# Four gated cross-attention layers on one core: the second layer's feed-forward chain 64 heads later, and the first layer's feed-forward and variances rearranged

### Which function is being tuned?

```
x = x + tanh(g_xattn[0]) * attention0(ctx, layernorm(x))   # 16 heads, context normalised, keys = context + tokens
x = x + tanh(g_ffn[0])   * feed0(layernorm(x))             # squared ReLU, shared (64 wide) + 8 routed experts, 2 best
x = x + tanh(g_xattn[1]) * attention1(layernorm(x), ctx)   # 16 heads of 8, probabilities times a given matrix
x = x + tanh(g_ffn[1])   * feed1(layernorm(x))             # x, h rounded to FP4 in blocks of 16, SiLU gate, width 352
x = x + tanh(g_xattn[2]) * attention2(layernorm(x), ctx)   # 16 heads of 8, bias and mask
x = x + tanh(g_ffn[2])   * feed2(layernorm(x))             # 32 experts, 8 chosen, + shared
x = x + tanh(g_xattn[3]) * attention3(ctx, ctx, layernorm(x))
x = x + tanh(g_ffn[3])   * feed3(layernorm(x))             # 8 experts, 2 chosen, capacity 512
```

### What does the change do?

In the heads stage every part of the feed-forward chain comes DELAY = 64 steps later, with the copies dealt to ScalarE in the steps where it now runs; SyncE stores the next layer's query immediately before it loads it. The first unit's queries are loaded after two of the four stacks, from the long stage, and TensorE issues its first scores ahead of its wait for the cleared banks. In attention 0 the variances are taken in chunks 0 to 2 of round 1, and GpSimd's inverse deviation after its sixth addition of that round instead of at the start of the next. Feed-forward 0 uses the routine of layers 2 and 3: hidden values on the partitions, 400 tokens in the columns, the gates turned, stored, and loaded back spread over partitions; the opening of the heads stage moved there. The old routine is gone.

```diff
@@ class Heads
+    DELAY = 4 * NH
...
@@ open_stacks
-        for j in range(4):
+        for j in range(2):
             self.stack_dma(sp, 0, j)
-        sp.wait_ge(self.bias_ready, 1)
-        self.load_mask(sp, 1)
-        sp.wait_ge(self.open_full, 9)
-        self.load_group_matrix(sp, 1)
...
@@ queries
-                sp.wait_ge(self.q_stored, 48)
-                self.load_q(sp, 0)
...
         def shares(s):
-            if s < B * H and s % H in (0, 8, 10):
+            if self.DELAY <= s - H < self.DELAY + (B + 2) * H and s % H in ((0, 8, 10) if s < B * H else (0, 2, 4, 8, 10)):
                 return "ava"
             return "vav" if s % 2 == 0 else "ava"
         def tail(s, offset):
-            u, rest = divmod(s - offset, H)
+            u, rest = divmod(s - offset - self.DELAY, H)
...
             for what, offset in (("T", 13), ("A", 14), ("U", 15), ("H", 20), ("F", 21), ("S", 29), ("Q", 35)):
-                extras[(u + 1) * H + offset].append((what, u))
+                extras[(u + 1) * H + self.DELAY + offset].append((what, u))
...
+                    sp.wait_ge(self.q_stored, 48)
+                    self.load_q(sp, 0)
+                    for j in range(2, 4):
+                        self.stack_dma(sp, 0, j)
+                    sp.wait_ge(bias_ready, 1)
+                    self.load_mask(sp, 1)
+                    sp.wait_ge(self.open_full, 9)
+                    self.load_group_matrix(sp, 1)
                     self.store_q(sp)
...
                         if n + 1 >= B:
+                            store_next_q(n + 1 - B)
                             sp.wait_ge(q2_stored, 48 * (n + 2 - B))
                         self.load_q(sp, n + 1)
-                        if 0 <= n - 3 < B:
-                            store_next_q(n - 3)
...
-                    pe.wait_ge(ready, 1)
                     for s in range(NS + TAIL):
                         if s < NS:
                             scores(s)
+                        if s == 0:
+                            pe.wait_ge(ready, 1)
...
-LN_AT0 = [{10: (0, 4), 11: (4, 8), 12: (8, 12)}, {10: (0, 4), 11: (4, 8), 12: (8, 12)},
+LN_AT0 = [{10: (0, 4), 11: (4, 8), 12: (8, 12)}, {0: (0, 4), 1: (4, 8), 2: (8, 12)},
...
@@ attention0, GpSimd
                     if n < B - 1 and j == 2:
-                        rstd(n + 1)
                         side(n + 1)
...
                         add(k - 1, c)
+                        if n < B - 1 and j == 1 and c == 6:
+                            rstd(n + 1)
...
-def ffn(nc, K, kind, XT, units, width, rows, down, gates=None, side="left", opening=None):
...
-def ffn_columns(nc, K, kind, XT, gates, wa, wg, down, n_units, per, side="left"):
+def ffn_columns(nc, K, kind, XT, gates, wa, wg, down, n_units, per, side="left", last=P, opening=None):
+    act_fn, rows = ACT.Silu if wg else ACT.Relu, [P] * (n_units - 1) + [last]
...
@@ ffn_columns, SyncE: store gT, load G, and then
+                if opening:
+                    opening.open_stacks(sp)
...
@@ ffn_columns, TensorE
+                        i_ = nc.tensor.matmul(a_ps[i % 2][0:rows[u], 0:cols], wa(u), XT[:, x * cols:(x + 1) * cols],
+                                              start=True, stop=True)
+                        if wg:
...
+                        i_.then_inc(up_full, 1)
...
@@ ffn_columns, VectorE
+                if opening:
+                    opening.open_split(dve, range(8, 12))
                 for i in range(steps):
...
+                    hi, a = h[i % NHID][0:r, :], sg[i % 2][0:r, :]
+                    v.tensor_tensor(hi, a, g_ps[i % 2][0:r, 0:cols] if wg else a, ALU.mult).then_inc(h_ready, 1)
...
-            ffn(nc, K, 0, XT, [(up[:, 0:512], None, 0, 512, (0, 8)), (up[:, 512:576], None, 512, 64, None)], 576,
-                [P] * 4 + [64], down, gates, "right", heads)
+            ffn_columns(nc, K, 0, XT, gates, lambda u: up[:, u * P:min((u + 1) * P, 576)], None,
+                        lambda u: down[0:64 if u == 4 else P, u, :], 5, 1, "right", 64, heads)
```

More of the change, by code:

```diff
@@ L2018, in _ @@
                     link(v.tensor_tensor(gates[:], sc[:], sel[:], ALU.mult))
-def ffn(nc, K, kind, XT, units, width, rows, down, gates=None, side="left", opening=None):
[L2029 to L2135, removed]
-                    for u, (_, wg, c0, n, e) in enumerate(units):
-                        dve.wait_ge(act_ready, load_no * NU + (u + 1))
-                        hu = h[nxt][:, c0:c0 + n]
-                        v.tensor_tensor(hu, sg[u % 2][:, 0:n], sg[u % 2][:, 0:n] if wg is None else g_ps[u % 2][0:T, 0:n],
-                                        ALU.mult).then_inc(h_ready, 1)
-                        if e is not None:
-                            dve.wait_ge(h_ready, load_no * NU + (u + 1))
-                            ne = e[1] - e[0]
-                            w = gates[:, b, e[0]:e[1]].rearrange("t (e a) -> t e a", a=1).broadcast_to([T, ne, n // ne])
-                            hv = hu.rearrange("t (e f) -> t e f", e=ne)
-                            v.tensor_tensor(hv, hv, w, ALU.mult).then_inc(h_gated, 1)
-                for n, t in enumerate(t_ps):
-                    v.memset(t[:], 0.0).then_inc(x_done, 1)
-                dve.wait_ge(x_done, 2)
-                v.memset(sg[0][:, 0:1], 0.0).then_inc(ready, 1)
-                if opening:
-                    opening.open_split(dve, range(8, 12))
-                products(0, 0, 0)
-                with dve.Fori(0, B // 2) as i:
-                    for par in range(2):
-                        n = i * 2 + par
-                        products(n + 1, (n + 1) % B, 1 - par)
-                        empty(dve, v.tensor_copy, n, "v", dve_out)
-                        dve.wait_ge(out_full, n + 1)
-                        v.scalar_tensor_tensor(out=X[:, n, :], in0=out_ps[0:T, 0:D], scalar=gate, in1=X[:, n, :],
-                                               op0=ALU.mult, op1=ALU.add).then_inc(x_done, 1)
@@ L2177, in ffn_columns @@
         oT = s.sb("oT", [P, B * T])
-        a_ps, g_ps, o_ps, t_ps = s.banks("a", 2), s.banks("g", 2), s.banks("o", 2), s.banks("t", 2)
+        a_ps, o_ps, t_ps = s.banks("a", 2), s.banks("o", 2), s.banks("t", 2)
+        g_ps = s.banks("g", 2) if wg else None
         t_full, gT_ready, stored = s.sem("gates_turned"), s.sem("gT_ready"), s.sem("gates_stored")
@@ L2195, in _ @@
                         sp.dma_start(G[u % NS_][64 * x:64 * x + 64, :], src).then_inc(loaded[u % NS_], 16)
+                if opening:
+                    opening.open_stacks(sp)
+            if opening:
+                @block.gpsimd
+                def _(pool):
+                    opening.open_pool(pool)
             @block.tensor
@@ L2207, in _ @@
                             pe.wait_ge(act_ready, i - 1)
-                        nc.tensor.matmul(a_ps[i % 2][:, 0:cols], wa(u), XT[:, x * cols:(x + 1) * cols], start=True, stop=True)
-                        if i >= 2:
-                            pe.wait_ge(h_ready, i - 1)
-                        nc.tensor.matmul(g_ps[i % 2][:, 0:cols], wg(u), XT[:, x * cols:(x + 1) * cols], start=True,
-                                         stop=True).then_inc(up_full, 1)
+                        i_ = nc.tensor.matmul(a_ps[i % 2][0:rows[u], 0:cols], wa(u), XT[:, x * cols:(x + 1) * cols],
+                                              start=True, stop=True)
+                        if wg:
+                            if i >= 2:
+                                pe.wait_ge(h_ready, i - 1)
+                            i_ = nc.tensor.matmul(g_ps[i % 2][0:rows[u], 0:cols], wg(u), XT[:, x * cols:(x + 1) * cols],
+                                                  start=True, stop=True)
+                        i_.then_inc(up_full, 1)
                     if i >= 2:
@@ L2218, in _ @@
                             pe.wait_ge(h_ready, i - 1)
-                        nc.tensor.matmul(o_ps[x][:, 0:cols], down(u), h[(i - 2) % NHID][:], start=(u == 0),
+                        nc.tensor.matmul(o_ps[x][:, 0:cols], down(u), h[(i - 2) % NHID][0:rows[u], :], start=(u == 0),
                                          stop=(u == n_units - 1)).then_inc(down_done, 1)
@@ L2236, in _ @@
                         act.wait_ge(h_ready, i - 1)
-                    nc.scalar.activation(sg[i % 2][:], a_ps[i % 2][:, 0:cols], ACT.Silu).then_inc(act_ready, 1)
+                    r = rows[i // 2]
+                    nc.scalar.activation(sg[i % 2][0:r, :], a_ps[i % 2][0:r, 0:cols], act_fn).then_inc(act_ready, 1)
                 for x in range(2):
@@ L2249, in _ @@
                         dve.wait_ge(down_done, i - NHID + 1)
-                    hi = h[i % NHID][:]
-                    v.tensor_tensor(hi, sg[i % 2][:], g_ps[i % 2][:, 0:cols], ALU.mult).then_inc(h_ready, 1)
+                    r = rows[u]
+                    hi, a = h[i % NHID][0:r, :], sg[i % 2][0:r, :]
```

(1 more changed line is left out.)

### What did one profiled run look like?

The page is one execution under the profiler, slowest core; times in us unless marked ns, Lnnn a source line. Parts: engine busy times, 40 slices in busy tenths (PEclk is TensorE's granted clock), DMA queues, the critical chain, the costliest instruction groups (busy, mean ns, idle before and its releaser), DMA issues. The chain is left out here.

```text
span 2114.7 us, 40016 instructions
## 1 busy us (share of the span) xinstructions
PE 1861.7 (88%) x15076; PEld 1318.6 (62%) x15076; DVE 1559.6 (74%) x2959; ACT 1212.9 (57%) x2017; POOL 971.2 (46%) x961
## 2 busy tenths in 40 slices
PE   3289999999999998769999999989989999778758
PEld 3246665666656564448677777767778888644444
DVE  3368777787787874568789999988988888655345
ACT  0156566565666563348666777767767777522322
POOL 1137667576676665137556766673324331000000
PEclk7589999999999999879789999999999999889979
DMA  1200000000000000455444444544444445033623
GB/s 52 78 27 29 15 15 15 14 17 14 28 15 15 1 1 22 134 44 126 115 125 109 105 104 93 119 104 111 111 111 107 107 128 131 2 88 91 153 77 90
DMA packets 85465, 150.38 MB, mean 71 GB/s; under 512 B 26560, under 2 KB 62672, under 8 KB 80540
## 3 DMA queue, kind: packets, MB, share of 16 engines
q1 hardware_dynamic: 80950, 128.83, 25.2%
q10 hardware_dynamic: 4326, 19.02, 3.3%
HBM read 119.94 MB, written 27.88 MB: 70 GB/s over the span
## 5 line engine op out<-in xcount | busy, mean ns | idle before, releaser
L1048 DVE CUSTOM_DVE_ANT_0 attn_prob<-attn_score,heads_bias 100x1444 f32<-100x1444 f32 x256 | 424.2, 1657 | 103.5 <-PE attn_score L843 101.1
L971 ACT ACTIVATE attn_prob<-attn_prob,attn_nmax 100x1444 f32<-100x1444 f32 x256 | 384.2, 1501 | 146.7 <-DVE attn_nmax L1048 139.8
L1366 POOL TENSOR_TENSOR attn_acc<-attn_acc,attn_z 121x400 f32<-121x400 f32 (+2 forms) x352 | 366.3, 1041 | 68.0 <-ACT attn_z L1529 19.9
L853 PEld LDWEIGHTS attn_ring<-k_ident,attn_prob 100*121 100x121 f32 (+1 forms) x3072 | 377.2, 192 | 27.3 <-issue 6.3
L1522 ACT ACTIVATE attn_z<-attn_score,attn_bias 121x400 f32<-121x400 f32 (+2 forms) x416 | 246.6, 593 | 228.5 <-PE attn_score L1403 225.6
L853 PE MATMUL attn_ring<-k_ident,attn_prob 100*121 100x100 f32 (+1 forms) x3072 | 376.2, 274 | 0.1
L1414 PE MATMUL attn_av<-attn_z,attn_V 121*128 121x400 f32 (+2 forms) x832 | 354.1, 511 | 0.0
L1403 PE MATMUL attn_score<-attn_Q,attn_kT 128*121 128x400 f32 (+2 forms) x832 | 351.0, 505 | 3.3 <-DVE attn_rm L1591 3.2
L1591 DVE SCALAR_TENSOR_TENSOR attn_rm<-attn_score,attn_bias,attn_rm 121x400 f32<-121x400 f32 (+2 forms) x384 | 242.4, 631 | 125.3 <-ACT attn_z L1522 121.7
L784 POOL TENSOR_TENSOR attn_pT<-attn_pT,heads_GT 121x400 f32<-121x400 f32 x216 | 221.3, 1042 | 148.6 <-ACT attn_pT L964 148.4
L964 ACT COPY attn_pT<-attn_ring 121x400 f32<-121x400 f32 x408 | 198.3, 490 | 97.4 <-PE attn_ring L853 85.2
(11 more groups left out here) (425 smaller groups left out, 2483.3 us busy)
## 6 DMA issues: line engine op xcount, KB each, us to landing
heads_stack<-keyparts SPq DMA_DIRECT2D x192, 270.8 KB
keyparts<-heads_kparts SPq DMA_DIRECT2D x16, 1083.0 KB, 5.3
ffn_G<-gates SPq DMA_DIRECT2D x56, 200.0 KB, 3.6
heads_keys<-ctxT ACTq DMA_DIRECT2D x14, 722.0 KB, 7.9
ctxT<-attn_ctxT SPq DMA_DIRECT2D x8, 722.0 KB, 3.3
attn_kT<-ctxT SPq DMA_DIRECT2D x8, 722.0 KB, 9.9
attn_ctx<-in_ctx SPq DMA_DIRECT2D x8, 665.5 KB
attn_V<-in_ctx SPq DMA_DIRECT2D x8, 665.5 KB
```

The costliest lines, as they stand in the source:

```text
L853: i_ = nc.tensor.transpose(ps[0:kc, x * T:(x + 1) * T], prob[:, s % NP, c0:c0 + kc], ident[0:T, 0:T])
L971: nc.scalar.activation(p, p, ACT.Exp, bias=nmax[:, n % 2, h_:h_ + 1], scale=-1.0, accum_out=den[:, n % 2, h_:h_ + 1]).then_inc(prob_ready, 1)
L1048: v.tensor_tensor_reduce(prob[:, s % NP, :], s_ps[0:T, 0:S2], bias[n % 2][:], 1.0, FLT_MAX, ALU.add, ALU.min, nmax[:, n % 2, h_:h_ + 1]).t ...
L1366: nc.gpsimd.tensor_tensor(a[0:kc, :], a[0:kc, :], zz[0:kc, c, :], ALU.add).then_inc(summed, 1)
```

### How long did it take before?

| what | value |
|---|---|
| time, median of 3 | 2118.95 us (2115.16 to 2120.36) |
| profiled execution | 2116.41 us, its span 2114.7 us |
| TensorE matmul busy | 1861.7 us, 88% |
| VectorE busy | 1559.6 us, 74% |
| ScalarE busy | 1212.9 us, 57% |
| GpSimd busy | 971.2 us, 46% |
| mean granted TensorE clock | 0.928 |
| TensorE in 200 to 300 us (attention 0) | 98.34 of 100 us busy, clock 1.00 |
| VectorE in attention 0, idle before its normalised values (line 1648) for GpSimd | 25.3 us in 7 waits |
| feed-forward 0 | 862.1 us (first clearing) to 904.8 us (last update of X) |
| heads stage, first and last scores | 923.3 us and 1814.5 us |

### Faster or slower?

The kernel now needs 3.3% less time.

| | before | after |
|---|---|---|
| median of 4 runs each | 2117.05 us (2113.48 to 2120.36) | 2047.68 us (2043.12 to 2053.07) |
| ratio | 1 | 0.9674, 95% interval 0.9640 to 0.9708 |
| span of the profiled execution | 2114.7 us | 2049.5 us |
| mean granted TensorE clock | 0.928 | 0.938 |

What follows compares the result with a forecast made beforehand. Three stages, each with its own limit: nearly full TensorE in attention 0, token turns in feed-forward 0, the chain's cost per head in the heads stage. 12 + 15 + 1 + 16 = 44 us off 2118.95 gives 2075 us, range 2052 to 2096.

Steps and rivals of the forecast that it cites:

- The chain's move, forecast 16 us: Heads stage: chain costs 1.0 us a head in layer two, 0.6 in three; 26 us at best, 16 taken.
- the discount of 10 us: Heads stage: part of the 26 us at best is lost, so 16 us was taken.
- first ground: Heads stage: second-layer windows without the chain rise to 3.7 us a head, so part of the 26 us is lost.
- second ground: Heads stage: the third layer takes more copies to ScalarE, so part of the 26 us is lost.
- Attention 0, forecast 12 us: First layer's attention: earlier variances and inverse deviations end TensorE's 14.3 us of stops for late maxima; about 12 us off.
- Feed-forward 0, forecast 15 us: First layer's feed-forward: in columns, with gates through DRAM, it ends near 888 us instead of 904.8 us; 15 us off.
- The first scores, forecast 1 us earlier: Heads stage's start: two stacks fewer and queries before the rest avoid a wait; perhaps 1 us more.
- The slower outcome: Heads stage: third layer pays 1.0 us more per chained head, second saves nothing, late queries delay stacks; 2155 us, chance 0.02.

### Why the forecast fell short

The forecast was 2075 us, 44 us less than before, with 2052 us as the low end of the range; the kernel takes 2047.7 us, 69 us less. The mechanisms that it named were there, but two terms of its sum were too small. For the move of the feed-forward chain (one sequence's normalisation, rounding and products, run between the heads of a later unit; a unit is the 16 heads of one sequence) it struck 10 of 26 us off, for a reason that the trace refutes. For attention 0 it counted TensorE's waits and put the clock behind them at nothing.

**Main cause of the gain in the long stage.** Several of the chain's VectorE operations are held up beside GpSimd's work in SBUF, above all beside the weighting of the probabilities, which only the second layer has. In each of units 1 to 7, the second layer's chained ones, one product of 0.29 us with two operands in SBUF took 3.2 to 3.35 us. In six of them it ended with the last of three GpSimd operations in a row. TensorE waited 2.8 to 3.2 us for it, and its clock then went to half (1.2 of 2.4 GHz), for 20.4 us the first time and for 6.8 us each after that. Such a unit takes 61.4 us (the first two 62.0 and 66.2 us), a free one 50.2 us. In the third layer, where GpSimd is busy 20 instead of 42 us per unit, a chained unit takes 54.3 us and a free one 49.0 us. The move takes four chained units out of the second layer. Cutting GpSimd's weight products from 400 to 4 elements shows the cause: a typical chained second-layer unit fell from 61.4 to 54.8 us, so some 6.6 of the chain's 11.2 us there are the price of GpSimd's weighting beside it. The kernel before fell from 2119.9 to 2068.3 us, and the kernel with only the chain moved took 2069.0 us with the same light products, so that the move, worth 28.9 us otherwise (2083.5 against 2112.4 us), was worth nothing that can be measured.

The Trainium skill says in SBUF — State Buffer, section "Who interferes with whom", that a VectorE instruction with two SBUF inputs contends with a GpSimd instruction that reads SBUF, and that the ports they share are an exclusive lock. The trace agrees: 3.35 us beside GpSimd and 0.29 us without it.

**The chain's move, forecast 16 us, measured 26.3 us in the changed kernel and 33.1 us in the trace of the move alone.** This is the largest error. The forecast had priced the chain at 1.0 us a head in the second layer and 0.6 us in the third, and 64 heads at the difference of 0.4 us, 26 us. Both prices were too high: by the units' lengths the chain costs 11.2 us in 16 heads, 0.70 us a head, and 5.3 us in 16 heads, 0.33 us a head. The windows of 50 us did not coincide with units. That the difference of 0.37 us came out near 0.4 us is luck. By the typical units the move would bring 4 x (11.2 - 5.3) = 23.6 us. The move alone brought 33.1 us in its trace, about 5 us more because units 1 and 2 were dearer than the other chained ones, and about 5 us more in units 5 to 8.

The step that failed is the discount of 10 us. Its first ground was that second-layer windows without the chain rise to 3.7 us a head. That is this window of the row maxima (line 1048) in the kernel before:

```profile
976.00:1026.00 50.00, 23.57 (x30) 0.94 0.54 137
```

It was not free of the chain, which began at 1000 us; the unit from 974.6 us took 62.0 us. The only unit without it, the first, took 49.7 us, even with half clock in 10.0 us of it, and after the change units 2 to 4 took 50.2 us. The second ground, the copies given to ScalarE in the third layer, has the wrong sign as far as the runs show: with the old dealing the move alone took 2092.9 us instead of 2083.5 us, with overlapping intervals, and in the traces each of units 9 to 12 took 1 us more. Of the 9.7 us more in the long stage 5.8 us lie in one unit at half clock.

The changed kernel kept 26.3 of the 33.1 us. Its first two units took 3.2 us more than with the chain alone moved, where TensorE waits 1.5 us for a stack of keys that the new opening loads later, and unit 6 took 5.8 us more.

**Attention 0, forecast 12 us, measured 20.9 us.** The step took TensorE's wait for late maxima, 14.3 us, as the most that could come back, less something. The mechanism was right: VectorE's 25.3 us of idling for GpSimd's inverse deviations are gone, and TensorE's idle time fell by 13.8 us. But the waits had a second price that the sum left out: TensorE's clock was at half for 13.7 us in this stage, and its busy time for the same instructions was 7.0 us longer than after, when it was never at half. With the variances and the inverse deviation moved alone the kernel took 2095.9 us against 2112.4 us, and the stage the same 666.4 us as in the full change. Between executions the half-clock part varies: 3.4 us of it in two other runs with the old order, and a stage of 683.1 us. So about 17 of the 20.9 us came off against those runs too.

**Feed-forward 0, forecast 15 us, measured 18.4 us.** The parts came near: 7.6 us to the first gated product (forecast 9 us), 16.7 us from there to the end (forecast 17 us, though its own terms, 10.3 us for ten steps and 4 us for the way back, add up to 14.3 us). The forecast end, 888 us, was itself 16.8 us before the old end at 904.8 us, and was written down as 15 us of gain. Alone, with its opening, this part brought 18.7 us (2093.7 against 2112.4 us).

**The first scores, forecast 1 us earlier, came 1.0 us later** after the end of feed-forward 0: the queries' load is issued only in the long stage now, and TensorE's first scores wait for that load.

**The slower outcome**, that the third layer would pay 1.0 us more per chained head, the second would save nothing, and the late queries would hold back the stacks, did not come: the third layer pays 5.3 us per unit, a third of a microsecond per head, and its units 9 to 12 ran without a stretch of half clock. Of the late stacks a small part did come, the wait of 1.5 us.

**The sum.** By the starts of operations in the two traces, 39.0 us came off before the first scores and 26.3 us in the long stage, 65.2 us in all with the remaining 0.1 us given back. The three parts alone were worth 16.5, 18.7 and 28.9 us, 64 us together against 69 us for the whole; the intervals are too wide to find anything in the difference.

Left open: unit 6 of the changed kernel took 67.5 us, with half clock in 20.5 us, where the kernel with only the chain moved took 61.7 us with 6.8 us. Of the 20.5 us, 13.7 us follow no wait of TensorE longer than 0.63 us. This was seen once in each and not followed.

### What carries over to other kernels?

Price a piece of work by what runs beside it, not by its own length: look up one of its VectorE operations in both places, since here the same product took 0.29 or 3.35 us depending on GpSimd. A wait of TensorE of 3 us has a second price in clock, so count the half-clock time behind it when a wait is to be removed. And before discounting an estimate for a slow-looking window, find out by the starts of its own steps what was in that window.

### What did the runs show of the hardware?

In six units of the kernel before VectorE was not let in between GpSimd operations that follow closely: the 3.35 us product ran through three of them, 1.44 and two of about 1.0 us, although it had started 0.2 us after the first. It happens with other pairs too. At the start of the changed feed-forward 0, beside GpSimd's bias and values, VectorE's casts of 128x480 elements took 1.59 and 1.35 us where those of 128x482 just before took 0.41 us, and the differences 1.60 instead of 0.66 us. In the third layer, both kernels have one place where a copy and a difference of 100 columns, mostly 0.2 to 0.3 us each elsewhere, last as long as the two operations that build the bias (start, length, engine, operation; kernel after):

```profile
1669.04 3.86 POOL L457 TENSOR_SCALAR heads_bias<-heads_pad 100x1444 f32<-100x1444 uint8 x1 [3.40 <-DVE attn_nmax L1053]
...
1669.81 3.16 DVE L1164 CAST attn_qparts<-attn_q 128x100 bf16<-128x100 f32 x1
1672.98 3.23 POOL L459 TENSOR_TENSOR heads_bias<-heads_bias,heads_group 100x1444 f32<-100x1444 f32 x1
1673.00 3.33 DVE L1166 TENSOR_TENSOR attn_qparts<-attn_q,attn_qparts 128x100 bf16<-128x100 f32 x1
...
1677.96 1.44 PE L847 MATMUL attn_score<-heads_stack,heads_Q 72*100 72x512 bf16 x3 [5.38 <-DVE attn_nmax L1053]
```

TensorE waits 5.4 us, and the clock is at half for 6.8 us after it. This is unit 14's 58.6 us after, and unit 10's 57.0 us before: the stall moved with the chain's end. The copy has one SBUF input and was held as well. It ended at 1672.97 us, just after the first bias operation and just before the second, so it did get in between two GpSimd operations less than 0.1 us apart.

The Trainium skill says in TensorE: Matmul & The Clock Gate, section "What's actually happening", that the gate is set by how busy TensorE has been recently and has only two levels. The records agree: in all profiled executions the clock was granted at 1.0 or 0.5 and nothing between. How surely the half follows a wait is not settled. Behind the waits of 2.8 us and more in the heads stage the clock fell in every unit. In attention 0, with seven waits of up to 4.0 us, it fell in three places in four executions and in one place in two. And three stretches at half in the heads stage, from 1054.4 and 1426.4 us before and from 1213.6 us after, came with only waits of 0.46 to 0.81 us shortly ahead of them.
